# Taps zeroed after the filters' scaling, strips read in memory order, and the small groups' convolutions on two halves of the array

## The chip, the cores and the metric

The kernel runs on one core of a Trainium2 chip. The metric is device time in microseconds (us) of one execution; the time before is the median of three runs. The engines are TensorE (PE, with its weight loads shown apart as PEld), VectorE (DVE), ScalarE (ACT), GpSimd (POOL) and SyncE (SP, which issues DMAs).

## What is computed

`x` is (4, 128, 64, 64) fp32: four images of 128 channels. Cut to what matters here, the reference is:

```python
def layer0(x):                    # x + involution of group-normalised x
    n = group_norm(x, G=32)
    red = einsum('bchw,oc->bohw', n, w_reduce) + b_reduce      # 128 -> 32 channels
    ker = einsum('bohw,ko->bkhw', red, w_span) + b_span        # 8 groups x 49 taps a pixel
    # out[channel] = sum over 7x7 taps, dilation 2, of patch * the pixel's own kernel
    return x + (patches(n, K=7, dil=2) * ker).sum(taps)

def layer1(t):                    # t: (4, 4096 tokens, 128)
    t = t + window_attention(layer_norm(t), heads=4, window=64)
    u = layer_norm(t)
    for i, frac in enumerate((1, 2, 4, 8)):      # four experts, each on a prefix of the tokens
        xi = u[:, :T // frac]
        # 16 spectral filters phi: causal convolutions of xi, and of xi * (-1)^t,
        # each mixed by its 128 x 128 matrix M_phi; plus 3 autoregressive taps
        s_i = spectral(xi, sigma, phi, M_plus[i], M_minus[i]) + ar(M_u[i], xi)
    return t + sum(weight_i * s_i)               # weights: hard gumbel gate over the experts
```

## The kernel before

The kernel is one program for the five engines, a row of blocks with a barrier between them. Inside a block every engine runs its own list of instructions in the order in which the code writes it, and waits on semaphores (`wait_ge`, `then_inc`); no scheduler moves anything. The blocks are: an opening block (filter tables, gate, statistics of `X`), the convolution, a layer norm, the attention, a second layer norm, a frequency transform with the autoregressive taps, and the last stage, which does the spectral filtering.

**Opening block.** VectorE makes the table `wave`, finds the largest filter value (`phi_m`) and scales the filters into `h_n` (line 385, which raises `phi_scaled`). TensorE then multiplies `wave` with `h_n` into `psF` (line 302), ScalarE and VectorE copy the products out, VectorE works out the gate and at last takes 32 statistics of `X` (line 430). GpSimd meanwhile waits for `wave_ready` and zeroes parts of the filters' tile `filt_sb` (lines 271 to 273) and the whole of `taps` (line 274), the weights of the convolution's kernel matmuls that the next block fills in.

**Convolution.** A unit is one image and one of the four parities of row and column (the taps lie two pixels apart), 16 units in all. GpSimd, ScalarE and VectorE fill `strip` with the padded image: the tile is [128 channels, 2 slots, 8 blocks, 38 rows, 10 columns], 4 columns of a block being its own and 6 those of its neighbours or the border. For each unit TensorE runs `reduce` (line 600: 4 matmuls of 256 columns, 128 channels to 3 x 32 rows, fp32; the trace shows each as two passes), `kernels` (line 611, f16: the 49 taps of each of 8 groups of channels), `windows` (line 623: transposes) and `involve` (line 636: window times kernel). `reduce` of the next unit is run in the middle of a unit. Its input is an access pattern over `strip`, whose innermost step goes over the 8 blocks, 380 elements apart, and its result `psW` is contiguous; ScalarE adds the bias (line 677, into `red`) and VectorE takes the low part (line 782).

**Last stage.** The work falls into four groups by the distance between filter segments and input. `GROUPS` gives for each its first segment, segments, pieces of input, frequency bins of one chunk and its set of matrices:

```python
GROUPS = ((4, 4, 16, 4, 0), (2, 2, 8, 8, 1), (1, 1, 4, 16, 2), (0, 1, 2, 16, 3))
```

With 192 bins the groups have 48, 24, 12 and 12 chunks, two of them (slots `s` = 0, 1) being under way at a time. A chunk has 8 units. For a unit TensorE runs the convolutions over pieces (`conv`, line 1681: f16, 4, 8, 16 and 16 matmuls of 256, 128, 64 and 64 columns in groups 0 to 3) into one of two buffers of `psC`, and 12 matmuls of `mixdown` (line 1701, 256 columns each) of the chunk before. ScalarE takes the high f16 part of `psC` into `Y` (line 1778), VectorE the low part (line 1822), and only then may the convolution after the next write that buffer. The rows of a convolution's operands are 6 rows for each piece: 96 in group 0, 48, 24 and 12 in groups 1 to 3. In groups 1 to 3 the code before uses all 128 rows, those without data being zero:

```python
self.rows = 6 * self.pieces if n == 0 else P
```

The zeros are put there by GpSimd: three fills of `F` (line 1629), two of `area` ahead of group 1 (lines 1631 and 1633), and one of `area` at the end of group 0 and of group 1 (line 1656), each behind the group's last transposes (`t_mm`). TensorE and SP wait for them (`f_zero`, `u_zero`).

SP loads a chunk as soon as the last convolution of the chunk that used its slot is done (`c_mm`): four rows of each piece's input to `area` (line 1583), the filters to `F` (line 1584), and two more rows of the input by two transfers (line 1586). Groups 1 to 3 read the input from `ufreq1` to `ufreq3`, copies of the end of `ufreq` that GpSimd makes during group 0 by 24, 12 and 6 DMAs (line 1643), one a chunk. At the end of a group TensorE transposes the results (line 1714) and runs an inverse transform (line 1725), VectorE adds them to `xo` (line 1840), which SP has loaded from `spill`, and GpSimd stores `xo` and loads the next group's matrices `M` (line 1621).

Of the kernel before, what the change touches and what calls it, by code (L numbers as in the profile page):

```python
# [13 lines left out]
P = 128  # L14
B = 4
# [12 lines left out]
CR = 32  # L28
# [62 lines left out]
def program(nc, x, w_reduce, b_reduce, w_span, b_span, w_qkv, w_proj, b_proj,  # L91
# [12 lines left out]
    ufreq_of = [ufreq] + [nc.dram_tensor(f"ufreq{n}", [BINS, 4 * g[2] * PIECE], F16, kind="Internal").ap()  # L104
# [10 lines left out]
    with top:  # L115
# [39 lines left out]
        with st0:  # L155
# [51 lines left out]
            with nc.Block() as block:  # L207
# [36 lines left out]
                def _(pool):  # L244
# [28 lines left out]
                    nc.gpsimd.memset(zero_v[:, :, 0, 15 * VK * 2:], 0.0).then_inc(filt_zero, 1)  # L273
                    nc.gpsimd.memset(taps[:], 0.0).then_inc(tap_zero, 1)
# [160 lines left out]
        with st1:  # L435
# [67 lines left out]
            with nc.Block() as block:  # L503
# [67 lines left out]
                def _(pe):  # L571
# [22 lines left out]
                    def reduce(b, d):  # L594
# [897 lines left out]
        with st4:  # L1492
# [30 lines left out]
            f_zero = sem("f_zero")  # L1523
            u_taken = [sem(f"u_taken{n}") for n in range(1, len(GROUPS))]
            u_zero = sem("u_zero")
# [6 lines left out]
            class Group:  # L1532
                def __init__(self, n, chunk, item, loads):
# [7 lines left out]
                    self.rows = 6 * self.pieces if n == 0 else P  # L1541
# [19 lines left out]
            with nc.Block() as block:  # L1561
                @block.sync
                def _(sp):
                    def load(g, i, s, first=False):
# [15 lines left out]
                        u_bin = 4 * n * PIECE  # L1580
                        at = i * (g.bins * u_bin)
                        whole = ufreq_of[g.n].tensor
                        sp.dma_start(U[0:4 * n], bass.AP(whole, at, [[PIECE, 4 * n], [u_bin, g.bins], [1, PIECE]])).then_inc(u_in[s], 16)  # L1583
                        sp.dma_start(Fs[0:6 * n], bass.AP(filt_rows[g.n].tensor, i * (g.bins * 6 * n * run), [[run, 6 * n], [6 * n * run, g.bins], [1, run]])).then_inc(u_in[s], 16)  # L1584
                        for ri in range(2):
                            sp.dma_start(U[(4 + ri) * n:(5 + ri) * n], bass.AP(whole, at + 2 * ri * n * PIECE, [[PIECE, n], [u_bin, g.bins], [1, PIECE]])).then_inc(u_in[s], 16)  # L1586
# [278 lines left out]
```

## Time and profile before

| | |
|---|---|
| time before, median of 3 runs | 2743.22 us (2740.28 to 2743.84) |
| the profiled execution's own time | 2737.35 us |
| its span | 2735.6 us |
| PE busy | 2440.8 us (89%) |
| DVE busy | 1726.0 us (63%) |
| ACT busy | 1452.9 us (53%) |
| POOL busy | 487.5 us (18%) |

The span runs from the first to the last instruction that the profiler recorded; the time has a little more around it. "Busy" counts the time in which an engine runs an instruction; waits on semaphores and the issuing of DMAs don't count. A busy TensorE is not one at its peak: its matmuls are pipelined, so their durations overlap, and the busy time is the union. The line numbers L... in all rows are those of the kernel. In a row of groups, a matmul is listed as output <- weights, input, with rows * columns of the weights and the rows x columns that stream.

### The profile page before, as it was taken

What the parts mean: (1) busy time and instruction counts of PE and PEld (TensorE: products, weight loads), DVE (VectorE), ACT (ScalarE), POOL (GpSimd) and SP (SyncE); (2) the same over time, 40 slices, a digit from 0 to 9 for tenths busy, and PEclk for the clock granted to TensorE, in tenths of its full rate; (3) what the DMA queues carried; (4) which work ended last, traced back from release to release, by engine and by line L of the source; (5) the groups of instructions that cost most, each with busy time, mean ns of one, the idle gap of its engine ahead of it and who ended that gap; (6) DMA issues with size and microseconds to landing.
All of it is one profiled execution on the core that took longest, in us unless ns stands there. A gap on an engine that the chain in (4) does not pass through costs nothing.

```text
span 2735.6 us, 79196 instructions
## 1 busy us (share of the span) xinstructions
PE 2440.8 (89%) x34045; PEld 1945.4 (71%) x34045; DVE 1726.0 (63%) x2320; ACT 1452.9 (53%) x1834; POOL 487.5 (18%) x468
## 2 busy tenths in 40 slices
PE   3498899868997698699999999999899998999998
PEld 1386777745665444278888888888788887887887
DVE  6664655676888634467767667672666673664663
ACT  1033333466776305466666666663666663664663
POOL 3344435202331039510000000001100001000000
PEclk9599999999999999899999999999999999999999
DMA  5111111118000129844544554445334335443211
GB/s 204 32 35 50 35 50 35 42 46 235 5 3 2 57 114 357 294 115 106 117 109 102 117 112 99 117 84 156 66 57 68 67 56 116 61 55 87 31 27 38
DMA packets 173466, 243.46 MB, mean 89 GB/s; under 512 B 46309, under 2 KB 110151, under 8 KB 170503
## 3 DMA queue, kind: packets, MB, share of 16 engines
q1 hardware_dynamic: 160807, 184.70, 29.9%
q0 software_dynamic: 12448, 55.58, 6.4%
q8 instruction: 177, 2.90, 0.5%
q14 instruction: 34, 0.28, 0.0%
HBM read 176.21 MB, written 105.07 MB: 103 GB/s over the span
## 4 chain that ended last, share of the span: by engine, by line
PE 54%; DMA 2%; DVE 1%; ACT 1%; issue 0%; SPq 0%; POOL 0%; DVEq 0%; POOLq 0%
PE psZ L1701 37%; PE psC L1681 13%; PE psZ L1725 3%; DMA area<-ufreq 1%; DVE Y L1822 1%; PE psT L1714 1%; DMA xo<-spill 1%; ACT Y L1778 1%; SPq L1586 0%; SPq L1584 0%; POOL area L1656 0%; SPq L1583 0%; POOL out_x L1652 0%; ACT zT L1795 0%; ACT area L1787 0%
## 5 line engine op out<-in xcount | busy, mean ns | idle before, releaser
L1822 DVE SCALAR_TENSOR_TENSOR Y<-psC,scales,Y 128x1024 f16<-128x1024 f32 x768 | 977.3, 1283 | 448.7 <-ACT Y L1778 448.5
L1701 PE MATMUL psZ<-Y,M 128*128 128x256 f16 x9216 | 1169.0, 275 | 0.0
L1778 ACT ACTIVATE Y<-psC,scales 128x1024 f16<-128x1024 f32 (+2 forms) x864 | 879.6, 1020 | 503.8 <-PE psC L1681 473.4
L1701 PEld LDWEIGHTS psZ<-Y,M 128*128 128x128 f16 x9216 | 867.2, 96 | 148.7
L1681 PE MATMUL psC<-F,area 128*128 128x64 f16 (+2 forms) x6144 | 481.4, 223 | 48.8 <-DVE Y L1822 26.3
L1681 PEld LDWEIGHTS psC<-F,area 128*128 128x128 f16 (+1 forms) x6144 | 362.8, 99 | 115.9 <-DVE Y L1822 52.6
L683 ACT ACTIVATE win<-psX 100x1024 f32<-100x1024 f32 x128 | 131.0, 1023 | 218.1 <-PE psX L623 218.0
L790 DVE COPY wide<-psW 100x1024 f32<-100x1024 f32 x128 | 152.3, 1220 | 41.4 <-PE psW L611 40.1
L623 PE MATMUL psX<-weights,strip 128*100 128x128 f32 x1024 | 141.8, 283 | 24.0 <-issue 13.2
L623 PEld LDWEIGHTS psX<-weights,strip 128*100 128x100 f32 x1024 | 114.0, 134 | 37.2 <-issue 22.9
L1621 POOL DMA_DIRECT2D M<-mats x16 | 11.5, 723 | 654.7 <-PE psZ L1701 628.1
L1643 POOL DMA_DIRECT2D ufreq<-ufreq x42 | 21.1, 501 | 588.0 <-PE psC L1681 588.0
L611 PE MATMUL psW<-red,taps 98*100 98x64 f16 x2048 | 114.4, 214 | 2.5 <-DVE red L782 0.9
L1066 POOL TENSOR_SCALAR_AFFINE_SELECT shared<-shared 64x1024 f32<-64x1024 f32 x64 | 73.1, 1142 | 230.8 <-ACT shared L1180 228.8
L636 PEld LDWEIGHTS psM<-wide,win 100*32 100x32 f32 x8192 | 85.5, 111 | 36.1 <-issue 32.5
L636 PE MATMUL psM<-wide,win 100*32 100x32 f32 x8192 | 100.9, 200 | 10.6 <-DVE wide L790 5.6
L611 PEld LDWEIGHTS psW<-red,taps 98*100 98x100 f16 x2048 | 105.2, 130 | 6.9 <-issue 1.4
L1840 DVE TENSOR_TENSOR xo<-psZ,xo 128x256 f32<-128x256 f32 x64 | 27.2, 426 | 130.3 <-PE psZ L1725 113.4
L782 DVE SCALAR_TENSOR_TENSOR red<-psW,bred_n,red 32x1024 f16<-32x1024 f32 x16 | 20.5, 1281 | 130.7 <-ACT red L677 130.7
L1379 PE MATMUL psA<-XN,mu 128*128 128x512 f32 (+1 forms) x240 | 90.9, 539 | 10.8 <-DVE mu L1447 8.3
L1409 PE MATMUL psF<-shared 128*128 128x512 f32 x192 | 89.6, 602 | 11.5 <-DVE shared L1485 11.5
L548 POOL TENSOR_SCALAR strip<-X,dstat 128x224 f32<-128x224 f32 (+1 forms) x48 | 57.7, 1220 | 219.0 <-PE psX L623 210.3
(222 smaller groups left out, 2402.4 us busy)
## 6 DMA issues: line engine op xcount, KB each, us to landing
area<-ufreq SPq DMA_DIRECT2D x84, 512.0 KB
ufreq<-shared SPq DMA_DIRECT2D x48, 512.0 KB, 5.4
area<-ufreq SPq DMA_DIRECT2D x168, 128.0 KB
ufreq<-ufreq POOLq DMA_DIRECT2D x42, 512.0 KB, 4.3
filt_rows<-filt SPq DMA_DIRECT2D x12, 1152.0 KB
F<-filt_rows SPq DMA_DIRECT2D x48, 288.0 KB
X<-in_x SPq DMA_DIRECT2D x4, 2048.0 KB, 16.9
mats<-mt SPq DMA_DIRECT2D x16, 512.0 KB, 3.3
```

What stands on the lines that cost most here:

```text
L611: last = nc.tensor.matmul(psW[0:WINP, (cl + 1 + g) % 2, at * BLKS:(at + 1) * BLKS], taps[:, g, at], red[:, cl % 2, at * BLKS:(at + 1) * BL ...
L623: last = nc.tensor.transpose(psX[0:WINP, nb * P:(nb + 1) * P], flat[:, nb, 40 * r:40 * r + WINP], ident[:])
L636: last = nc.tensor.matmul(bank[32 * ct:32 * ct + 32, :, r % 2 * 4:r % 2 * 4 + 4, nb * 4:nb * 4 + 4], win[:, r % 2, nb, 32 * ct:32 * ct + 3 ...
L683: nc.scalar.activation(win[:, r % 2].rearrange("p n c -> p (n c)"), psX[0:WINP], ACT.Copy).then_inc(t_out, 1)
L790: nc.vector.tensor_copy(band[:, cl % 2, :, g], src).then_inc(w_out, 1)
L1379: last = nc.tensor.matmul(psA[:, t % 2, c0:c1], mu[:, ne - 1, a], XN[:, b, lo:lo + 2 * (c1 - c0) - 1:2], start=(a == 0), stop=(a == AR - 1))
L1409: last = nc.tensor.matmul(psF[:, f % 2, half], fwd[:, d * P:(d + 1) * P], uT[:, p % 2, half * CH:(half + 1) * CH], start=True, stop=True)
L1681: last = nc.tensor.matmul(psC[:, par, at:at + n], U[:, w, par, b], Fs[:, w, :, 1 - par:3 - par], start=True, stop=True, skip_group_check=True)
L1701: last = nc.tensor.matmul(psZ[:, s, 0:COLS], M[:, mh, kq], bass.AP(Y, first, [[8 * YP, P], [across, 2], [XS, 2], [2, XS // 2]]), start=(kq ...
L1725: last = nc.tensor.matmul(psZ[:, y % 2, 0:SEG], zT[:, y % 2, d * P:(d + 1) * P], inv[:, d], start=(d == 0), stop=(d == DB - 1), skip_group ...
L1778: nc.scalar.activation(dst, src, ACT.Copy, scale=scales[:, 0:1]).then_inc(y_hi, 1)
L1822: nc.vector.scalar_tensor_tensor(out=low, in0=src, scalar=scales[:, 0:1], in1=high, op0=ALU.mult, op1=ALU.subtract).then_inc(y_lo, 1)
```

## The change

Three edits are made at once.

1. **Opening block.** GpSimd waits for `phi_scaled`, which VectorE raises behind line 385, before it zeroes `taps`.
2. **`reduce`.** The input pattern over `strip` now has the 4 neighbouring columns innermost, then 8 rows (40 elements apart), then the 8 blocks (380 apart), which is the order in memory; the output is written through a rearranged pattern of `psW`, so that every element lands where it did. The 4 matmuls have 256 columns as before.
3. **Small groups.** In groups 1 to 3 the operands are put twice on the partitions: their 48, 24 or 12 rows start at partition 0 and again at partition 64. A unit's convolutions are split by bins: the first half uses the rows from 0 on, the second those from 64 on, in turn (`h` = 0, 1, 0, 1, ...). Only the rows with data are used, so the zero fills, `f_zero` and `u_zero` go. The copies `ufreq1` to `ufreq3` now hold all 6 rows of a piece, made by two DMAs a chunk instead of one, so SP loads a chunk by two transfers of the input and two of the filters. At the turn from group 1 to group 2 SP's second load waits for the last transposes (`t_mm`) instead of the fill. Numbers and columns of the matmuls stay as they were.

```diff
@@ opening block, GpSimd
                     nc.gpsimd.memset(zero_v[:, :, 0, 15 * VK * 2:], 0.0).then_inc(filt_zero, 1)
+                    pool.wait_ge(phi_scaled, 1)
                     nc.gpsimd.memset(taps[:], 0.0).then_inc(tap_zero, 1)
@@ convolution, TensorE: reduce
-                            src = bass.AP(strip, cl % 2 * (8 * GRID * 10) + (m + 3) * 10 + 3, [[16 * GRID * 10, P], [1, 4], [40, 8], [GRID * 10, 8]])
-                            last = nc.tensor.matmul(psW[0:3 * CR, cl % 2, m * 4 * BLKS:(m + 1) * 4 * BLKS], wrT[:], src,
+                            src = bass.AP(strip, cl % 2 * (8 * GRID * 10) + (m + 3) * 10 + 3, [[16 * GRID * 10, P], [GRID * 10, 8], [40, 8], [1, 4]])
+                            dst = psW[0:3 * CR, cl % 2, m * 4 * BLKS:(m + 1) * 4 * BLKS].rearrange("p (c r n) -> p n r c", c=4, r=8)
+                            last = nc.tensor.matmul(dst, wrT[:], src,
@@ last stage
-                    self.rows = 6 * self.pieces if n == 0 else P
+                    self.rows = 6 * self.pieces
+                    self.tiles = 1 if n == 0 else 2
@@ last stage, SP: load
-                        if first and g.n == 1:
-                            sp.wait_ge(u_zero, 2)
                         if first and g.n:
-                            sp.wait_ge(f_zero, g.n)
-                            sp.wait_ge(u_taken[g.n - 1], 16 * COPIES[g.n])
+                            sp.wait_ge(u_taken[g.n - 1], 32 * COPIES[g.n])
...
+                        if g.n:
+                            for h in range(2):
+                                rows = slice(64 * h, 64 * h + 6 * n)
+                                sp.dma_start(U[rows], bass.AP(ufreq_of[g.n].tensor, i * (g.bins * 6 * n * PIECE), [[PIECE, 6 * n], [6 * n * PIECE, g.bins], [1, PIECE]])).then_inc(u_in[s], 16)
+                                sp.dma_start(Fs[rows], bass.AP(filt_rows[g.n].tensor, i * (g.bins * 6 * n * run), [[run, 6 * n], [6 * n * run, g.bins], [1, run]])).then_inc(u_in[s], 16)
...
                         if g.n == 1:
-                            sp.wait_ge(u_zero, 4)
+                            sp.wait_ge(t_mm, g.item + g.items)
                             load(groups[2], 1, 1)
@@ last stage, GpSimd
-                    for n in range(1, len(GROUPS)):
-                        nc.gpsimd.memset(F[:, n], 0.0).then_inc(f_zero, 1)
-                    slots = area[:, 0:8192].rearrange("p (s h z) -> p s h z", s=2, h=2)
-                    nc.gpsimd.memset(slots[:, :, 1], 0.0).then_inc(u_zero, 1)
...
-                        if g.n < 2:
-                            pool.wait_ge(t_mm, g.item + g.items)
-                            nc.gpsimd.memset(area[:, (8192, 14336)[g.n]:(14336, 16384)[g.n]], 0.0).then_inc(u_zero, 1)
@@ last stage, TensorE: conv
-                        for wl in range(g.bins // 4):
-                            w = wg * (g.bins // 4) + wl
+                        per = g.bins // 4
+                        for wl in range(per // g.tiles):
                             for b in range(B):
-                                at = (wl * B + b) * n
-                                last = nc.tensor.matmul(psC[:, par, at:at + n], U[:, w, par, b], Fs[:, w, :, 1 - par:3 - par],
-                                                        start=True, stop=True, skip_group_check=True)
+                                for h in range(g.tiles):
+                                    rows = slice(64 * h, 64 * h + g.rows)
...
+                                    of = h * (per // g.tiles) + wl
+                                    w, at = wg * per + of, (of * B + b) * n
+                                    last = nc.tensor.matmul(psC[:, par, at:at + n], U[:, w, par, b], Fs[:, w, :, 1 - par:3 - par],
+                                                            start=True, stop=True, skip_group_check=True)
```

Three places show how instructions move; the line numbers are those of either kernel. The first is GpSimd's list at the end of the opening block. Before:

```order
L267 MEMSET eps_col 128x1
L271 MEMSET filt_sb 96x8x768 [waits wave_ready]
L272 MEMSET filt_sb 96x8x672
L273 MEMSET filt_sb 96x8x96
L274 MEMSET taps 98x12800
L207 UNCONDITIONAL_BRANCH
```

And with the change:

```order
L267 MEMSET eps_col 128x1
L271 MEMSET filt_sb 96x8x768 [waits wave_ready]
L272 MEMSET filt_sb 96x8x672
L273 MEMSET filt_sb 96x8x96
L275 MEMSET taps 98x12800 [waits phi_scaled]
L207 UNCONDITIONAL_BRANCH
```

The fill of `taps` keeps its place as the block's last instruction of GpSimd and has a wait of its own.

The second is GpSimd's list in the last stage, from the copies on (`M<-mats` loads the next group's matrices). Before:

```order
L1629 MEMSET F 128x3072 x3
L1631 MEMSET area 128x2x2048
L1633 MEMSET area 32x2x2048 [waits u_zero]
L1643 DMA ufreq<-ufreq 32x8192 [waits c_mm] x24
L1643 DMA ufreq<-ufreq 64x4096 [waits c_mm] x12
L1643 DMA ufreq<-ufreq 128x2048 [waits c_mm] x6
L1621 DMA M<-mats 128x2x1024 [waits m_used] x4
L1652 DMA out_x<-xo 128x512 [waits o_added] x16
L1656 MEMSET area 128x6144 [waits t_mm]
L1621 DMA M<-mats 128x2x1024 [waits m_used] x4
L1652 DMA out_x<-xo 128x512 [waits o_added] x8
L1656 MEMSET area 128x2048 [waits t_mm]
```

And the end of it with the change:

```order
L1642 DMA ufreq<-ufreq 32x4x2048 [waits c_mm]
L1644 DMA ufreq<-ufreq 32x2x2048
L1627 DMA M<-mats 128x2x1024 [waits m_used] x4
L1653 DMA out_x<-xo 128x512 [waits o_added] x16
L1627 DMA M<-mats 128x2x1024 [waits m_used] x4
L1653 DMA out_x<-xo 128x512 [waits o_added] x8
```

All fills are gone from the list, those ahead of the copies too, and each copy has become two DMAs.

The third is SP's load of one chunk in group 1's loop. Before:

```order
L1583 ISA [waits c_mm]
L1583 DMA area<-ufreq 32x8x1024
L1584 ISA
L1584 DMA F<-filt_rows 48x8x192
L1586 DMA area<-ufreq 8x8x1024
L1586 ISA
L1586 DMA area<-ufreq 8x8x1024
```

And with the change:

```order
L1583 ISA [waits c_mm]
L1583 DMA area<-ufreq 48x8x1024
L1584 ISA
L1584 DMA F<-filt_rows 48x8x192
L1583 DMA area<-ufreq 48x8x1024
L1584 DMA F<-filt_rows 48x8x192
```

Four DMAs stay four, but each of the two transfers of the input takes all 48 rows, and the filters are fetched twice. On TensorE the order of the instructions is the same before and after; what changes is the rows of the array that a convolution uses and the pattern that `reduce` reads and writes.

## Rows read from the trace of the kernel before

**Rows 1.** Windows by stage: us; PE, PEld, DVE, ACT, POOL busy; clock; DMA, GB/s.

```profile
88.00:520.00 432.00, 379.67 (x10839) 311.59 (x10840) 253.34 (x324) 140.59 (x138) 191.43 (x199) 0.93 0.14 41
...
1922.00:2268.00 346.00, 339.15 (x3688) 293.65 (x3689) 241.47 (x190) 228.58 (x259) 5.22 (x1) 0.98 0.36 60
```

**Rows 2.** Timeline of the opening block: start us, us, engine, line, what.

```profile
25.32 4.58 POOL L272 MEMSET filt_sb<- 96x5376 f16 x1
...
26.45 0.95 DVE L378 TENSOR_REDUCE phi_m<-h_raw 128x1 f32<-128x768 f32 x1 [6.35 <-DMA h_raw<-in_L_ffn_phi]
...
27.85 1.94 SPq L221 DMA_DIRECT2D X<-in_x  x4
...
29.21 12.48 DVE L385 TENSOR_SCALAR h_n<-h_raw,phi_m 128x768 f32<-128x768 f32 x1
...
30.52 10.77 POOL L274 MEMSET taps<- 98x12800 f16 x1
...
41.75 18.43 PE L302 MATMUL psF<-h_n,wave 128*96 128x384 f32 x48 [12.97 <-DVE h_n L385]
...
68.65 19.09 DVE L430 BATCH_NORM_STATS2 bn<-X 128x6 f32<-128x512 f32 x32
```

**Rows 3.** Tile `X` until 120 us: from issue to landing of its four loads.

```profile
DMA to landing us min/median/max: 10.3/16.9/24.4
```

**Rows 4.** Groups by shape: xcount | busy us, mean ns | idle before.

```profile
L600 PE MATMUL psW<-strip,wrT 128*96 128x256 f32 x128 | 61.7, 638 | 5.0 <-POOL strip L548 4.9
...
L1725 PE MATMUL psZ<-inv,zT 128*128 128x256 f32 x384 | 93.3, 381 | 2.0 <-ACT zT L1795 1.1 <-DVE xo L1840 0.9
...
L1379 PE MATMUL psA<-XN,mu 128*128 128x256 f32 x96 | 25.1, 412 | 8.3 <-DVE mu L1447 8.3
...
L1701 PE MATMUL psZ<-Y,M 128*128 128x256 f16 x9216 | 1169.0, 275 | 0.0
```

**Rows 5.** Timeline of a unit in group 1.

```profile
2101.08 0.61 PE L1681 MATMUL psC<-F,area 128*128 128x128 f16 x8
...
2101.52 1.52 PE L1701 MATMUL psZ<-Y,M 128*128 128x256 f16 x12
...
2102.89 0.61 PE L1681 MATMUL psC<-F,area 128*128 128x128 f16 x8
```

**Rows 6.** Timeline of a unit in group 2, TensorE alone.

```profile
2336.77 0.63 PE L1681 MATMUL psC<-F,area 128*128 128x64 f16 x16
...
2337.23 1.52 PE L1701 MATMUL psZ<-Y,M 128*128 128x256 f16 x12
```

**Rows 7.** Timeline of the attention stage, TensorE alone.

```profile
782.52 1.02 PE L1148 MATMUL psG<-shared,weights 128*128 128x512 f32 x2
...
783.38 1.04 PE L1121 MATMUL psT<-weights,shared 128*128 128x128 f32 x8
...
784.25 1.02 PE L1084 MATMUL psQ<-XN,weights 128*128 128x512 f32 x2
...
785.21 1.15 PE L1096 MATMUL psG<-weights,XN 128*64 128x64 f32 x32
...
786.29 1.10 PE L1136 MATMUL psT<-shared 64*32 64x64 f32 x64
...
787.32 0.91 PE L1110 MATMUL psS<-shared 32*64 32x64 f32 x64
```

**Rows 8.** Windows over one load in group 2 (columns as in rows 1).

```profile
2405.00:2410.00 5.00, 5.00 (x81) 4.24 (x80) 3.38 (x3) 3.52 (x7) 0.00 (x0) 1.00 0.96 118
...
2410.00:2419.00 9.00, 9.00 (x141) 7.95 (x140) 6.16 (x6) 5.50 (x5) 0.00 (x0) 1.00 0.27 30
```

**Rows 9.** Timeline of the turn from group 1 to 2.

```profile
2288.85 0.76 DVE L1840 TENSOR_TENSOR xo<-psZ,xo 128x256 f32<-128x256 f32 x2 [16.86 <-DMA xo<-spill]
...
2315.12 1.09 PE L1681 MATMUL psC<-F,area 128*128 128x64 f16 x32 [3.37 <-POOL area L1656]
...
2331.21 0.98 PE L1681 MATMUL psC<-F,area 128*128 128x64 f16 x15 [3.44 <-DMA area<-ufreq]
```

More of the change, by code:

```diff
@@ L103, in program @@
                  for n, g in enumerate(GROUPS)]
-    ufreq_of = [ufreq] + [nc.dram_tensor(f"ufreq{n}", [BINS, 4 * g[2] * PIECE], F16, kind="Internal").ap()
+    ufreq_of = [ufreq] + [nc.dram_tensor(f"ufreq{n}", [BINS, 6 * g[2] * PIECE], F16, kind="Internal").ap()
                           for n, g in enumerate(GROUPS) if n]
@@ L1522, in program @@
             stored = [sem(f"stored{n}") for n in range(4)]
-            f_zero = sem("f_zero")
             u_taken = [sem(f"u_taken{n}") for n in range(1, len(GROUPS))]
-            u_zero = sem("u_zero")
             UNITS = 8
@@ L1579, in load @@
                         n = g.pieces
[L1580 to L1586, printed above, removed]
+                        if g.n:
[3 more added lines that the diff above has]
+                                sp.dma_start(Fs[rows], bass.AP(filt_rows[g.n].tensor, i * (g.bins * 6 * n * run), [[run, 6 * n], [6 * n * run, g.bins], [1, run]])).then_inc(u_in[s], 16)
+                        else:
+                            u_bin = 4 * n * PIECE
+                            at = i * (g.bins * u_bin)
+                            sp.dma_start(U[0:4 * n], bass.AP(ufreq.tensor, at, [[PIECE, 4 * n], [u_bin, g.bins], [1, PIECE]])).then_inc(u_in[s], 16)
+                            sp.dma_start(Fs[0:6 * n], bass.AP(filt_rows[0].tensor, i * (g.bins * 6 * n * run), [[run, 6 * n], [6 * n * run, g.bins], [1, run]])).then_inc(u_in[s], 16)
+                            for ri in range(2):
+                                sp.dma_start(U[(4 + ri) * n:(5 + ri) * n], bass.AP(ufreq.tensor, at + 2 * ri * n * PIECE, [[PIECE, n], [u_bin, g.bins], [1, PIECE]])).then_inc(u_in[s], 16)
                     def load_x(t, g):
@@ L1625, in _ @@
                     load_matrices(groups[0])
-                    for n in range(1, len(GROUPS)):
-                        nc.gpsimd.memset(F[:, n], 0.0).then_inc(f_zero, 1)
-                    slots = area[:, 0:8192].rearrange("p (s h z) -> p s h z", s=2, h=2)
-                    nc.gpsimd.memset(slots[:, :, 1], 0.0).then_inc(u_zero, 1)
-                    pool.wait_ge(u_zero, 1)
-                    nc.gpsimd.memset(slots[96:P, :, 0], 0.0).then_inc(u_zero, 1)
                     turn = 2
@@ L1638, in _ @@
                         width = groups[n].pieces * PIECE
-                        rows = 4 * BINS // COPIES[n]
+                        bins = BINS // COPIES[n]
                         for part in range(COPIES[n]):
+                            src, dst = part * bins * U_BIN + U_HL - width, part * bins * 6 * width
                             pool.wait_ge(c_mm, UNITS * turn)
                             turn += 1
-                            pool.dma_start(bass.AP(ufreq_of[n].tensor, part * rows * width, [[width, rows], [1, width]]),
-                                           bass.AP(ufreq.tensor, part * rows * U_HL + U_HL - width, [[U_HL, rows], [1, width]])).then_inc(u_taken[n - 1], 16)
+                            pool.dma_start(bass.AP(ufreq_of[n].tensor, dst, [[6 * width, bins], [width, 4], [1, width]]),
+                                           bass.AP(ufreq.tensor, src, [[U_BIN, bins], [U_HL, 4], [1, width]])).then_inc(u_taken[n - 1], 16)
+                            pool.dma_start(bass.AP(ufreq_of[n].tensor, dst + 4 * width, [[6 * width, bins], [width, 2], [1, width]]),
+                                           bass.AP(ufreq.tensor, src, [[U_BIN, bins], [U_RI, 2], [1, width]])).then_inc(u_taken[n - 1], 16)
                     for g in groups:
```

7 lines of the change are left out of this document (2 added, 5 removed).

## The prediction

> **What bounds the kernel now.** I read the windows by stage first. In the convolution stage (88 to 520 us) and in the steady part of group 1 of the last stage (1922 to 2268 us) TensorE is busy 88% and 98% of the time, while VectorE and ScalarE stay at 70% or less [rows 1]; groups 2 and 3 look the same. So time comes off only where TensorE's own work shrinks or where TensorE stands and waits. The opening block is the other kind: a chain over several engines sets its end. I followed that chain in the timeline [rows 2]. The scaling of the filters (line 385, VectorE, 768 elements) takes 12.48 us and ends at 41.69, 0.4 us after GpSimd's zeroing of `taps` ends at 41.29. A reduction over as many elements takes 0.95 us beside another GpSimd zeroing [rows 2], so it is this scaling that is held, and the zeroing of `taps` is what holds it. Behind it wait the filters' matmuls (41.75), the filters' copies, the gate's small operations and at last the 32 statistics of `X` on VectorE, which end at 87.74, the block's end.
>
> **Taps zeroed after the scaling.** The new wait stands in front of the last instruction of GpSimd in this block, so nothing queues behind it. GpSimd finishes the filters' zeroing just before 30.52 [rows 2]; then VectorE gets its turn and needs the 0.4 us which it took after the release. The scaling then ends near 31.0 instead of 41.69: 10.7 us earlier. The zeroing runs from there to about 42, beside subtractions that read PSUM, which like the reduction I expect not to be held; `taps` is first written in the next block. Two things could eat the gain. The statistics need `X`, which lands at most 24.4 us after its issue [rows 3], issued from 27.85 to 29.8 [rows 2], so by 54.2; they would start at 68.65 - 10.7 = 58.0, after that. The other is the first filter products' own pace, which an earlier start may change by a us or two. **-10.7, from -8 to -11.**
>
> **Strips read in memory order.** The 64 reductions appear as 128 fp32 passes of 256 columns, at 61.7 us busy: 0.482 us a pass [rows 4]. The inverse transform's passes of the same 256 columns, read without a gap, cost 93.3/384 = 0.243 us, and the passes that read every second fp32 of `XN` cost 25.1/96 = 0.261 [rows 4]. The old read jumps 1520 bytes at every column; the new one takes runs of four neighbours. The nearest row is the read of every second element, so I take 0.261: 128 x (0.482 - 0.261) = 28.3 us, at best 30.6 us with 0.243. TensorE is the stage's bound, ScalarE's bias copy and VectorE's subtraction follow the reduction and move forward with it, so all of it should reach the end. The price is that PSUM is now written at jumps of 256 bytes, column by column; no matmul in this trace does that. Its lower bound is nothing. The upper is that a broken write costs what the broken read costs now, 0.482, and the gain is zero. For the lower one speaks that the f16 mixing matmuls write and accumulate 256 columns in 1169/9216 = 0.127 us [rows 4], so PSUM takes a column in 0.5 ns, and an fp32 pass brings one in 0.95 ns: even a write at half that speed would just keep up. I take nothing. **-28, from -30.6 to 0.** The Trainium skill (Advanced Engine Details and Errata, Memory Cachelines) says the opposite of PSUM: its lines hold two fp32 values, and any pattern that isn't contiguous slows matmuls significantly. By that rule this term would be zero or a loss; it is a rival below.
>
> **Small groups on two halves of the array.** In groups 1 to 3 a unit is a set of convolutions and then 12 mixing matmuls: in group 1, 0.44 us for 8 matmuls of 128 columns and 1.37 for the mixing, 1.81 in all [rows 5]; in group 2, 0.46 for 16 matmuls of 64 columns [rows 6]; group 3 has the shapes of group 2. There are 23, 11 and 11 steady chunks of 8 units: 184, 88 and 88, 360 units. If two halves work side by side, the convolutions take half: 0.22 and 0.23 less a unit. That tiles do run side by side is visible in the attention stage [rows 7]: a 64-column fp32 pass alone is 0.055 us (half of 0.87/8), but 32 passes in two tiles take 1.08 us (0.034 each) and 64 passes in four tiles 1.03 us (0.016 each).
>
> But the same rows price the change of tiling. Two 512-column passes take 0.86 us ahead of another full-array matmul (782.52 to 783.38) and 0.96 ahead of a tiled one (784.25 to 785.21): 0.10 us to leave a tiling. The two tiled runs are longer than their passes explain (32 x 0.0275 = 0.88, 64 x 0.0138 = 0.88) by 0.20 and 0.15, which holds that and the first weights, loaded with nothing to hide them. The mixing uses the full array, so the new kernel changes tiling twice in every unit: at least 2 x 0.10, at most 2 x 0.20. A convolution's f16 weights load within its 0.029 us (0.46/16), so little comes on top of the 0.10: I take 0.24. The saving of 0.22 to 0.23 is gone: +0.02 a unit in group 1, +0.01 in groups 2 and 3, 184 x 0.02 + 176 x 0.01 = **+5 us, from -9 (0.20) to +64 (0.40).** TensorE stays the bound, so shorter waits for VectorE give nothing. Each group's first chunk has convolutions alone and no changes; VectorE and ScalarE pace it. I give it 1 us each, **-3**.
>
> **Loads, copies and fills.** Each load now fetches its rows twice, whole. In group 2 the old load moves 5 us at 118 GB/s and then 9 us at 30 GB/s, with 0.27 of the DMA engines busy [rows 8]: the second stretch is the two narrow transfers of 4 rows each, which are gone. The new one moves some 1.7 MB through transfers of 24 rows instead of 16; at 118 GB/s that is 14 us, at 1.5 times that 9.5. A load is issued when a chunk's last convolution is done and wanted a chunk and a mixing later, 8 x 1.81 + 1.37 = 15.9 us. It stays hidden, by 2 us at the worse rate. Group 1's rows are twice as many, group 3's bytes half. The copies into the small groups' arrays grow by half and stay under group 0's units. The zero fills of `F` and `area` go; those early in group 0 delay nobody. But at the turn from group 1 to 2 TensorE waits 3.37 us for the fill of `area` and, one chunk later, 3.44 us for the load issued behind that fill [rows 9]. Both waits go, since the load now follows the last transposes: **-6.8**, from -8 to -3 if the doubled load is late. The loads ahead of `xo` at this turn, for which VectorE waits until 2288.85 [rows 9], I count as equal.
>
> **The sum.** -10.7 - 28.3 + 5 - 3 - 6.8 = -43.8. The profiled execution took 2737.35 us (span 2735.6 and 1.75 around it) and would take 2694. It lies 5.9 us under the median of the runs, 2743.22, so the median I predict is 2743 - 44 = 2699, say **2700 us**.
>
> **Rivals.**
> - *Broken PSUM writes are as dear as broken reads.* The reductions stay at 0.482 and the term of 28 is lost: 2700 + 28 = 2728. For it: no row shows such a write. Against: the headroom of two above. The page named above would give this time or a later one.
> - *The halves don't overlap* (slower than before). Weights of all 128 columns are loaded for each half; no row shows that with tiles, all tiled rows have 32 or 64 columns of weights. If a half waits for the other, the convolutions keep 0.44 to 0.46 and every unit pays 0.24 for the changes: 360 x 0.24 = 86 instead of +5 - 3, so 2700 + 84 = 2784. It decides from 0.13 us a unit on, where the loss eats the other 46. Against: the two- and four-tile runs do overlap.
> - *Each change of tiling costs 0.20*: +64 instead of +5, 2759.
> - *No drain between full rows and half rows*: all tiled rows also differ in columns. Then 360 x 0.22 = 80 us come off instead of 5 put on, 2615.
> - *The order of zeroing changes nothing*, since something else holds the scaling: 2711. Its end 0.4 us after the zeroing's speaks against it.
>
> **How the numbers follow.** The forecast has 0.57, dear PSUM writes 0.17, serial halves 0.11, dear changes 0.05, free changes 0.06, the first edit idle 0.04. A range from 2684 (loose ends of the forecast: -9 in the units, -2 of the reads and the turn, some us of the runs' spread) to 2735 (the second case with a little loss) leaves out the two dear cases and the free one, 0.22. The forecast's own range is 2684 to 2715. 0.2% (5.5 us) is about what can be told from no change. Faster 0.80, same 0.05 (mixtures near zero), slower 0.15.
>
> **What would show it.** Line 386 at about 0.4 us of its own work and the block's end near 77; the reduction at 0.24 to 0.27 us a pass and the stage 28 us shorter; in group 1 convolutions of 0.22 us with about 0.1 us lost at either side, and a unit of 1.80 to 1.85; no wait for `area`'s fill at the turn to group 2. The prediction is wrong if the pass of the reduction stays above 0.4 us, if the unit falls below 1.7 or rises above 1.9, or if TensorE waits for loads within groups.

## The result and the profile after

The changed kernel takes 2699.98 us, median of 4 runs (2694.93 to 2708.11), where the kernel before took 2743.53 beside it: ratio 0.9849, 95% interval 0.9836 to 0.9862. The forecast was 2700. That the median was met to the microsecond says little: the terms below missed by up to 9 us, with both signs.

The profiled execution took 2701.1 us (span 2699.3), 36.3 less than the one of before (span 2735.6). Divided at the first start or the last end of a line in both traces, the difference lies here (us, worked out from the timelines):

```
stretch, up to                                 before     after    difference
opening block, to the convolution's first matmul  88.06     76.94    -11.1
convolution, to its last matmul                  447.72    428.34    -19.4
norms, attention, frequency transform            618.68    621.17     +2.5
group 0 with its end                             766.03    766.19     +0.2
group 1, to its first transpose                  363.35    363.06     -0.3
turn, to group 2's first convolution              31.28     32.57     +1.3
group 2 with its end                             206.18    200.95     -5.2
group 3, to the last inverse transform           203.38    199.98     -3.4
rest                                              10.92     10.11     -0.8
```

The third stretch holds no edit. Over the 14 traces of this study it lasted from 612.7 to 622.7 us, so single executions differ by some us without a reason in the code; a term of a few us is better read in its own stretch than in the total.

Read the stages first, as in [rows 1]. The windows of the changed kernel over the convolution and over group 1's steady part (us; busy us of PE, PEld, DVE, ACT, POOL; TensorE's clock; DMA share, GB/s):

```profile
77.00:505.00 428.00, 368.29 (x11394) 319.19 (x11398) 259.35 (x333) 147.45 (x145) 198.34 (x207) 0.94 0.15 43
1894.00:2240.00 346.00, 333.84 (x3690) 238.66 (x3691) 241.54 (x190) 228.08 (x259) 0.01 (x1) 0.98 0.89 120
```

TensorE is still the busiest engine in both. What stands out is the DMA share in group 1: 0.89 instead of 0.36 [rows 1].

The timeline of the changed kernel's opening block, against [rows 2]:

```profile
25.31 4.58 POOL L272 MEMSET filt_sb<- 96x5376 f16 x1
...
29.24 1.06 DVE L386 TENSOR_SCALAR h_n<-h_raw,phi_m 128x768 f32<-128x768 f32 x1
...
29.83 1.14 POOL L273 MEMSET filt_sb<- 96x768 f16 x1
...
30.36 18.71 PE L303 MATMUL psF<-h_n,wave 128*96 128x384 f32 x48 [1.54 <-DVE h_n L386]
...
30.92 10.76 POOL L275 MEMSET taps<- 98x12800 f16 x1
```

In the kernel before, the fill in between was:

```profile
29.84 0.73 POOL L273 MEMSET filt_sb<- 96x768 f16 x1
```

The scaling takes 1.06 us instead of 12.48. It ends 0.41 us after GpSimd's fill of line 272 (25.31 + 4.58 = 29.89), one fill earlier than forecast: it gets in ahead of the fill of line 273, which takes 1.14 us instead of 0.73, longer by just these 0.41. In the kernel before, the scaling had been waiting since 29.21 as well, and two fills (29.84 and 30.52) went ahead of it. All 11 traces with the new wait show the first order, the three without it the second. So it matters that no further fill is queued behind that of line 273; why it does is not shown.

The reduction in the groups by shape of the changed kernel, and the inverse transform, against [rows 4]:

```profile
L603 PE MATMUL psW<-strip,wrT 128*96 128x256 f32 x128 | 38.8, 449 | 5.0 <-POOL strip L549 4.9
...
L1724 PE MATMUL psZ<-inv,zT 128*128 128x256 f32 x384 | 94.7, 385 | 5.1 <-DVE xo L1839 4.0 <-ACT zT L1794 1.1
```

38.8/128 is 0.303 us a pass: between the 0.482 of before and the forecast 0.261. The second row's idle time has grown from 2.0 to 5.1 us; 4.0 of it are now waits for VectorE's adding to `xo` (0.9 before).

A unit of group 1 in the changed kernel's timeline (TensorE), against [rows 5], and a unit of group 2, against [rows 6]:

```profile
2101.28 0.40 PE L1680 MATMUL psC<-F,area 48*128 48x128 f16 x8
2101.61 1.54 PE L1700 MATMUL psZ<-Y,M 128*128 128x256 f16 x12
2103.08 0.40 PE L1680 MATMUL psC<-F,area 48*128 48x128 f16 x8
```

```profile
2331.48 0.41 PE L1680 MATMUL psC<-F,area 24*128 24x64 f16 x16
2331.82 1.53 PE L1700 MATMUL psZ<-Y,M 128*128 128x256 f16 x12
2333.28 0.41 PE L1680 MATMUL psC<-F,area 24*128 24x64 f16 x16
```

Start to start the convolutions take 0.33 us instead of 0.44, the mixing 1.47 instead of 1.37: 0.10 us is lost at either side, and the unit is where it was, 1.80.

The turn from group 1 to 2 in the changed kernel's timeline, against [rows 9]:

```profile
2255.70 0.87 PE L1713 MATMUL psT<-weights,area 128*128 128x128 f32 x6 [0.72 <-ACT area L1786]
...
2263.76 0.76 DVE L1839 TENSOR_TENSOR xo<-psZ,xo 128x256 f32<-128x256 f32 x2 [20.00 <-DMA xo<-spill]
...
2264.33 1.93 PE L1724 MATMUL psZ<-inv,zT 128*128 128x256 f32 x6 [3.98 <-DVE xo L1839]
...
2288.27 0.64 PE L1680 MATMUL psC<-F,area 24*128 24x64 f16 x32
```

The wait of 3.37 us for the fill is gone: group 2's first convolution follows the last inverse transform. But VectorE now waits for `xo` until 8.1 us behind the first transpose (before: 2288.85 against 2283.84, 5.0 us), and TensorE waits 3.98 us for VectorE.

### The profile page after: what moved, and what is told of

It is laid out like the page before. It is cut to its first block, busy times and chain, and to the rows that moved or that the text cites. A ratio compares the mean times of both kernels' runs of the same rounds, so it can differ in the third digit from the quotient of the medians.

```text
span 2699.3 us, 79140 instructions
## 1 busy us (share of the span) xinstructions
PE 2404.0 (89%) x34045; PEld 1839.4 (68%) x34045; DVE 1713.6 (63%) x2320; ACT 1451.2 (54%) x1834; POOL 490.5 (18%) x503
## 4 chain that ended last, share of the span: by engine, by line
PE 53%; DMA 3%; DVE 1%; ACT 1%; SPq 0%; issue 0%; POOL 0%; DVEq 0%; POOLq 0%
PE psZ L1700 38%; PE psC L1680 11%; PE psZ L1724 3%; DMA F<-filt_rows 2%; DVE Y L1821 1%; DMA xo<-spill 1%; PE psT L1713 1%; ACT Y L1777 1%; DMA area<-ufreq 0%; SPq L1583 0%; SPq L1584 0%; ACT zT L1794 0%; ACT area L1786 0%; SPq L1591 0%; POOL out_x L1653 0%
## 5 line engine op out<-in xcount | busy, mean ns | idle before, releaser
L1680 PE MATMUL psC<-F,area 96*128 96x256 f16 (+3 forms) x6144 | 394.1, 221 | 52.7 <-DVE Y L1821 33.4
L1680 PEld LDWEIGHTS psC<-F,area 96*128 96x128 f16 (+3 forms) x6144 | 247.3, 96 | 177.8 <-issue 76.3
L1724 PE MATMUL psZ<-inv,zT 128*128 128x256 f32 x384 | 94.7, 385 | 5.1 <-DVE xo L1839 4.0
L1488 DVE TENSOR_TENSOR shared<-psF,shared 128x1024 f16<-128x1024 f32 x48 | 58.8, 1225 | 57.5 <-ACT shared L1441 57.5
```

Of the source, the lines that this page charges most:

```text
L1680: last = nc.tensor.matmul(psC[:, par, at:at + n], U[:, w, par, b], Fs[:, w, :, 1 - par:3 - par], start=True, stop=True, skip_group_check=True)
L1724: last = nc.tensor.matmul(psZ[:, y % 2, 0:SEG], zT[:, y % 2, d * P:(d + 1) * P], inv[:, d], start=(d == 0), stop=(d == DB - 1), skip_group ...
```

## The experiments

**One edit at a time.** Each is the kernel before with one of the three edits of the diff.

> The kernel before with the first edit alone: GpSimd waits for the filters' scaling before it zeroes taps. In the profile of the changed kernel the opening block ended 11.1 us earlier, its scaling took 1.06 us instead of 12.48. If that shift reaches the end of the program, the time is 2743.5 - 11 = 2732.5 us, between 2729 and 2736. Rival: a later block takes the 11 us back (the barrier behind the opening block is followed by a block whose loads were not issued earlier), then 2743.

> The kernel before with the second edit alone: reduce reads its strips in memory order and writes PSUM through the rearranged pattern. The changed kernel's profile shows 38.8 us of reductions instead of 61.7 and a convolution stage that is 19.4 us shorter. If the stage's gain is that of this edit, the time is 2743.5 - 19 to 23 = 2720 to 2725. Rival: the stage was shortened by the earlier zeroing as well, then 2730 or more; second rival: the difference of the stage and of the reductions (3.5 us) is only the spread of one execution, then 2720.

> The kernel before with the third edit alone: small groups on two halves, with its loads, copies and without fills. From the two profiles: group 1 -0.3 us, turn to group 2 +1.3, group 2 -5.3, group 3 -3.4, together -7.7, so 2736 (2732 to 2739). Rival, the terms as forecast (+5 - 3 - 6.8): 2738.7. Second rival: the doubled loads, which keep the DMA engines 0.85 busy in group 1 instead of 0.36, cost as much in some executions as the edit brings; then 2741 to 2746 and a wider spread.

Beside 2739.57 us of before: taps 2727.50 (ratio 0.9953, 0.994 to 0.9965), strips 2718.56 (0.9929, 0.9915 to 0.9943), halves 2731.98 (0.9962, 0.9948 to 0.9975). The expected times were reckoned from 2743.5, so the differences are what can be compared: 12.1, 21.0 and 7.6 us. All three edits bring something, and the product of the ratios, 0.9845, is the whole change's 0.9849 within its interval: nothing shows the edits disturbing each other. The taps' gain reaches the end in full (12.1 us by the medians; the opening block is 11.6 shorter in this run's trace). In the strips' trace the convolution, from its first reduction to its last matmul, takes 408.4 us against 426.3; in the trace with the taps' edit alone 426.3 again. So that stage's gain is the strips' own. The halves' 7.6 us are what the stages of the two profiles add up to (7.6), not the zero of the second rival.

**Who pays for the reduction: the write or the read.** Two variants of the changed kernel: one with the write made contiguous, one with the old read kept.

```diff
-                            dst = psW[0:3 * CR, cl % 2, m * 4 * BLKS:(m + 1) * 4 * BLKS].rearrange("p (c r n) -> p n r c", c=4, r=8)
-                            last = nc.tensor.matmul(dst, wrT[:], src,
+                            last = nc.tensor.matmul(psW[0:3 * CR, cl % 2, m * 4 * BLKS:(m + 1) * 4 * BLKS], wrT[:], src,
```

> The changed kernel, but reduce writes PSUM contiguously: its columns come out in another order, so the convolution's kernels belong to other pixels; no instruction is added or left out. In the changed kernel a pass of the reduction starts 0.275 us after the one before, in the kernel before 0.460, while the inverse transform's passes of 256 columns without a gap start 0.216 apart. If the jumps in PSUM cost the rest (0.059), a pass takes 0.216 to 0.235 here and the reductions some 31 us busy. If reading runs of four costs it, it stays at 0.27 to 0.28 and 38.8 us busy.

```diff
-                            src = bass.AP(strip, cl % 2 * (8 * GRID * 10) + (m + 3) * 10 + 3, [[16 * GRID * 10, P], [GRID * 10, 8], [40, 8], [1, 4]])
+                            src = bass.AP(strip, cl % 2 * (8 * GRID * 10) + (m + 3) * 10 + 3, [[16 * GRID * 10, P], [1, 4], [40, 8], [GRID * 10, 8]])
```

> The changed kernel, but reduce reads its strips in the old order and still writes PSUM at jumps of 256 bytes: the columns come out in another order, so kernels belong to other pixels; no instruction is added or left out. Read and write together: if the slower of the two sets the pace, a pass starts 0.46 us after the one before, as in the kernel before. If each adds its own cost, 0.46 + 0.06 = 0.52. If the write at jumps alone were as dear as the old read (the rival of the prediction), it could not have been 0.275 in the changed kernel; this run would then show 0.46 as well and the straight write decides.

The groups by shape of the straight write:

```profile
L602 PE MATMUL psW<-strip,wrT 128*96 128x256 f32 x128 | 39.0, 451 | 4.9 <-POOL strip L549 4.9
```

And of the old read with the new write:

```profile
L603 PE MATMUL psW<-strip,wrT 128*96 128x256 f32 x128 | 61.8, 639 | 4.9 <-POOL strip L549 4.9
```

39.0 against 38.8 and 61.8 against 61.7: the write has no share in it, at either pace (0.275 us and 0.460 from the start of a pass to that of the next, as with the other write). Of the two, the read alone sets the price. The times were 2706.62 and 2716.31, one execution each.

**What in the read costs.** Three variants, each the straight write with another pattern over `strip` (runs of 8, runs of 2, aligned runs of 4, in this order); starts and steps are in elements of 4 bytes.

```diff
-src = bass.AP(strip, cl % 2 * (8 * GRID * 10) + (m + 3) * 10 + 3, [[16 * GRID * 10, P], [GRID * 10, 8], [40, 8], [1, 4]])
+src = bass.AP(strip, cl % 2 * (8 * GRID * 10) + (m + 3) * 10 + 3, [[16 * GRID * 10, P], [GRID * 10, 8], [80, 4], [1, 8]])
+src = bass.AP(strip, cl % 2 * (8 * GRID * 10) + (m + 3) * 10 + 3, [[16 * GRID * 10, P], [GRID * 10, 8], [20, 16], [1, 2]])
+src = bass.AP(strip, cl % 2 * (8 * GRID * 10) + ((m + 3) * 10 + 2) // 4 * 4, [[16 * GRID * 10, P], [GRID * 10, 8], [40, 8], [1, 4]])
```

> As the straight write, but reduce reads runs of 8 neighbours, 32 of them, from other places of the strip (so its values belong to other pixels). With 256 jumps a pass starts 0.460 us after the one before, with 64 jumps 0.275, without jumps (the inverse transform's passes) 0.216. If each jump costs the same, 0.9 ns, 32 jumps give 0.216 + 0.029 = 0.245. If what counts is that a run does not fill or misses a line of memory, or that any jump at all makes the pass slow, it stays near 0.275.

> The same with runs of 2 neighbours, 128 of them (values from other pixels again). By 0.9 ns a jump: 0.216 + 0.117 = 0.333 us from pass to pass. If a run costs by the lines of memory that it touches, and pairs that start at an odd element touch two, it is up to 0.460.

> As the straight write with runs of 4, but each run starts at a multiple of 16 bytes within the strip instead of 4, 8 or 12 bytes behind one (values from other pixels). By jumps alone nothing changes: 0.275 us. If the cost is that a run crosses a border of 16 bytes, the passes fall towards 0.216.

The groups by shape of the runs of 8:

```profile
L602 PE MATMUL psW<-strip,wrT 128*96 128x256 f32 x128 | 35.3, 420 | 4.9 <-POOL strip L549 4.9
```

Of the runs of 2:

```profile
L602 PE MATMUL psW<-strip,wrT 128*96 128x256 f32 x128 | 49.8, 541 | 5.0 <-POOL strip L549 4.9
```

And of the aligned runs of 4:

```profile
L602 PE MATMUL psW<-strip,wrT 128*96 128x256 f32 x128 | 32.8, 401 | 5.0 <-POOL strip L549 4.9
```

From pass to pass (mean of the seven steps in a group of eight, each step's median taken) that is 0.244, 0.347 and 0.226 us; the times, one execution each, were 2689.03, 2703.53 and 2690.70. The first step of a group is longer than the others, by 0.07 us with the reads in memory order and by 0.035 with the old one; the others are 0.216 in the aligned run, the inverse transform's, 0.234 in the runs of 8, 0.265 in the changed kernel and 0.455 in the kernel before. **64 jumps cost nothing in the aligned run, and 64 in the changed kernel cost 0.05.** So a fixed price for each jump falls, though the runs of 8 came out at just the 0.245 that it gave; between these two kernels, crossing a border of 16 bytes is what costs. (Runs of the changed kernel start 4 or 12 bytes behind a border; the 8 of the expectation doesn't occur.)

What fits all five patterns is the number of 16-byte pieces of `strip` that a pass touches at a jump or a crossing. Runs that start one or three elements behind a border touch 2 pieces as fours and 3 as eights: 128 and 96 a pass; the aligned fours touch 64, the old read 256. The runs of 2 show two cases in one kernel: those of even `m` start one element behind a border and stay inside (128 pieces), those of odd `m` straddle one (256). Their steps, read in order from the trace, are 0.33, 0.27 | 0.43, 0.44 | 0.28, 0.26 | 0.43: the same number of jumps, and 0.27 or 0.43 by the pieces alone. In all, 64, 96, 128 and 256 pieces give 0.216, 0.234, 0.265 to 0.27 and 0.43 to 0.455: an added piece costs 0.6 ns at first and 1.5 at last. Pieces that follow each other in memory cost next to nothing: the read of every second element [rows 4] takes some 128 of them in a step of 0.227. That the count of pieces is the cause is a reading of these few points, not a shown rule: how far apart the pieces lie was not varied by itself.

The Trainium skill (Advanced Engine Details and Errata, Memory Cachelines) gives SBUF lines of 16 bytes and wants at least two accesses on a line. The size agrees with these passes; two accesses were not enough here where each pair is a jump away (0.27 against 0.216). What the Trainium skill says there of PSUM, that any pattern that isn't contiguous slows matmuls, the straight write contradicts for fp32 passes of 0.265 us; whether it would show in passes of 0.216 was not tried.

**One half only.** Do the halves overlap, and what does a change of rows cost?

```diff
-                                    rows = slice(64 * h, 64 * h + g.rows)
+                                    rows = slice(0, g.rows)
```

> The changed kernel, but all convolutions of groups 1 to 3 use the rows from partition 0 on, none the second half (which is loaded all the same): same result, same number of matmuls, same changes between half and full rows, nothing to overlap. If the halves do run side by side and a change costs 0.10 us, a unit grows from 1.80 to 1.37 + 0.44 + 0.20 = 2.01 us, 360 units give +76 us and the time is 2776. If the halves did not overlap in the changed kernel (and the change of rows were nearly free), the unit stays at 1.80 and the time at 2700.

The timeline of a unit of group 2 (TensorE) there:

```profile
2442.00 0.64 PE L1680 MATMUL psC<-F,area 24*128 24x64 f16 x16
2442.57 1.53 PE L1700 MATMUL psZ<-Y,M 128*128 128x256 f16 x12
2444.03 0.64 PE L1680 MATMUL psC<-F,area 24*128 24x64 f16 x16
```

The convolutions take 0.57 us instead of 0.34, the mixing 1.46 as in the changed kernel. The median unit is 2.017 us in group 1 (changed: 1.797, before: 1.807) and 2.033 in groups 2 and 3 (1.807, 1.827). So the overlap is worth the full 0.22 to 0.23 us, the two changes of rows cost 0.21, and they cost it without the second half too. Units explain 184 x 0.220 + 176 x 0.226 = 80 us; the time was 2798.77, some 20 more than the 2776 expected. It is one execution. Windows over the start of group 2 show where from (us, PE busy, clock, DMA share, GB/s):

```profile
2321.00:2345.00 24.00, 16.72 (x220) 0.61 0.71 149
2345.00:2370.00 25.00, 25.00 (x194) 0.50 0.36 72
2370.00:2400.00 30.00, 30.00 (x373) 0.88 0.35 67
```

And of the changed kernel there:

```profile
2288.00:2312.00 24.00, 14.99 (x280) 0.72 0.74 160
2312.00:2337.00 25.00, 24.65 (x376) 1.00 0.54 105
2337.00:2367.00 30.00, 29.57 (x466) 1.00 0.63 120
```

In both the clock is low while the first chunk's convolutions wait for VectorE. With two halves it is back at 1.00 in the window behind; with one half TensorE stays at 0.50, that is 1.2 GHz, for all of the next 25 us although it is busy throughout. Group 3 shows the same (0.58 over 2575 to 2600, against 0.97 over 2506 to 2531 in the changed kernel), group 1 with its 48 rows less of it (0.90 over 1905 to 1930, against 0.97). In the kernel before, with all rows, the same places of groups 2 and 3 show 1.00.

**The `xo` loads ahead of group 2's load.**

```diff
+                        early = 4 if g.n == 1 else 0
+                        for t in range(g.item // 2, g.item // 2 + early):
+                            load_x(t, g)
                         if g.n < 3:
                             load(groups[g.n + 1], 0, 0, True)
...
-                        for t in range(g.item // 2, (g.item + g.items) // 2):
+                        for t in range(g.item // 2 + early, (g.item + g.items) // 2):
                             load_x(t, g)
```

> The changed kernel, with the first four loads of xo for group 1's end issued ahead of the load for group 2. In the changed kernel VectorE waits for xo until 8.1 us after the first transposes and TensorE 3.98 us for VectorE; the inverse transform of 16 items takes 32.6 us where 8 items take 13.7 without a wait. If the place in SP's queue is the cause, the turn shrinks to 27 to 28 us, 5 to 6 us off: 2700 - 5 = 2695. Rival: the DMA engines are full there whatever the order, so that the load for group 2 comes late instead; then the wait moves to the first convolutions of group 2 and the time stays at 2700.

2690.98 us (ratio to before 0.9832, 0.9811 to 0.9853). From the first transposes to the last inverse transform the turn takes 26.7 us instead of 32.6, no wait for `xo` is left in it, and group 2's first convolution doesn't wait for its load either:

```profile
2249.65 0.42 DVE L1842 TENSOR_TENSOR xo<-psZ,xo 128x256 f32<-128x256 f32 x1 [14.68 <-PE psZ L1727]
...
2273.59 0.64 PE L1683 MATMUL psC<-F,area 24*128 24x64 f16 x32
```

So the place in SP's queue was the cause, and 5.9 us come back in that stretch. In the time the gain isn't clear of noise: the interval overlaps that of the changed kernel (0.9836 to 0.9862).

**Only the border of `strip` zeroed.** The same hold of VectorE by GpSimd stands once more in the next block. The changed kernel:

```profile
77.42 5.17 POOL L525 MEMSET strip<- 128x6080 f32 x1
...
78.39 4.27 DVE L727 TENSOR_SCALAR wide<-wr_raw,rnorm 96x128 f32<-96x128 f32 x1
```

```diff
-                    nc.gpsimd.memset(strip[:], 0.0).then_inc(frame, 1)
+                    nc.gpsimd.memset(strip[:, :, :, 0:3], 0.0).then_inc(frame, 1)
+                    nc.gpsimd.memset(strip[:, :, :, 35:GRID], 0.0).then_inc(frame, 1)
+                    nc.gpsimd.memset(strip[:, :, 0, 3:35, 0:3], 0.0).then_inc(frame, 1)
+                    nc.gpsimd.memset(strip[:, :, 7, 3:35, 7:10], 0.0).then_inc(frame, 1)
...
```

> The changed kernel, with GpSimd zeroing only the border of strip at the start of the convolution block (four small fills instead of one of 5.17 us); the inner part is written by the strips anyway. There VectorE's scaling of 96x128 fp32 took 4.27 us until 82.66, when that fill ended (82.6). If a GpSimd fill holds VectorE's scaling as in the opening block, it now ends before 80 and the block's first reduction (98.5) comes 2 to 4 us earlier: 2700 - 3 = 2697. Rival: the scaling waits for something else there, then it ends at 82.7 as before and the time stays.

In this kernel's timeline:

```profile
76.85 0.29 POOL L527 MEMSET strip<- 128x192 f32 x1
76.95 0.48 DVE L730 TENSOR_SCALAR wide<-wr_raw,rnorm 96x128 f32<-96x128 f32 x1
...
93.22 1.99 PE L606 MATMUL psW<-strip,wrT 128*96 128x256 f32 x4 [4.88 <-POOL strip L552]
```

The scaling takes 0.48 us instead of 4.27, and the first reduction comes at 93.2 instead of 98.5; the opening block itself was 1.4 us shorter in this execution, so about 4 us are the edit's. 2689.19 us, ratio 0.9822 (0.9801 to 0.9844), again not clear of the changed kernel's interval.

**Both together.**

> The changed kernel with both further edits: xo's first four loads ahead of group 2's load, and only the border of strip zeroed. Alone they took 5.9 us off the turn (32.6 to 26.7) and 5.3 us off the way to the first reduction (98.5 to 93.2). They lie in different blocks, so they should add: 2700 - 11 = 2689, that is 0.9796 of the kernel before by the profiles; by the medians of their own runs (2691 and 2689) rather 2682 to 2685. If one of the two gains was spread alone, it is 2690 or more.

2687.75 us where before took 2736.98: ratio 0.9823 (0.9809 to 0.9837). In its trace both gains stand (turn 26.7 us, first reduction at 93.8). It is 1.8% under the kernel before, not told apart from either edit alone. Whether the two add in the time stays open: either alone had as good a ratio within its interval, the expected 0.9796 lies below this interval, and in the trace of both the stretch without any edit (norms to frequency transform) took 622.6 us, 10 more than in the trace with the `xo` loads alone.

## Why the prediction came out right, step by step

**Taps: right.** -11.1 us in the block for a forecast of -10.7, -11.6 with the edit alone. The mechanism stands: these scalings by VectorE don't run beside a big GpSimd fill; they end 0.4 us after it in the opening block (fills of 10.77 and 4.58 us) and 0.07 us after it over `strip` (5.17 us). With the fill moved or cut down they take 1.06 and 0.48 us. "Then VectorE gets its turn" came one fill earlier than the prediction had it (30.30 instead of 31.0). The reduction beside another fill is not held (0.95 us), and neither are the subtractions that read PSUM (0.59 us beside the fill of `taps`, and 0.59 in the kernel before, where no fill runs beside them). The Trainium skill (SBUF — State Buffer, SBUF: two separate sides) calls it an exclusive lock on a port pair, held for a whole instruction; the traces agree with the hold, and show no more of the ports.

**Strips: the mechanism right, the size off.** The step that failed is the choice of the row: "The nearest row is the read of every second element, so I take 0.261". It measured 0.303, 22.9 us instead of 28.3 in the passes. The read of every second element touches as many 16-byte pieces, but one after the other; the new read jumps, and by starting one or three elements behind a border each run touches two pieces. By alignment, not by its jumps, it costs 0.05 us a pass more than a straight one. "I take nothing" for the write was right, and the rival of dear PSUM writes falls.

A second miss is in "all of it should reach the end". Of 22.9 us, 19.4 came off the stage. That some is lost holds in the other traces too, how much does not: from the first reduction to the last matmul the four traces with the old read took 425.5 to 427.4 us, the seven with the new one 405.0 to 411.2, by the means 18.6 less. Its TensorE was idle 448.0 - 392.5 = 55.5 us before and 428.0 - 368.3 = 59.7 after, over windows that span the stage. The waits of TensorE before, over that stage (us in all, times, longest):

```profile
PE psM L636 <- issue: 4.4, 6, 1.2
...
PE psW L611 <- issue: 0.7, 2, 0.4
```

And in the changed kernel:

```profile
PE psM L639 <- issue: 6.1, 9, 1.4
...
PE psW L614 <- issue: 2.4, 7, 0.7
```

3.4 of the 4.2 us more of idle time are time in which TensorE waited for nothing that the profile shows. That it was its instructions that came no faster is likely but only argued; no run here shows it.

**Halves: near zero as forecast, a little better.** "I take 0.24" for the two changes of rows; they cost 0.21, close to the lower bound of 0.20 from the attention stage [rows 7]. So a unit is not 0.01 to 0.02 longer but 0.010 and 0.020 shorter: -184 x 0.010 - 176 x 0.020 = -5.4 us instead of +5. The rivals of serial halves, of dear changes and of free changes all fall with the run on one half: overlap 0.22, changes 0.21.

**Loads.** "It stays hidden" failed in group 1, by 2.7 us. Waits of TensorE there in the changed kernel (us in all, times, longest):

```profile
PE psC L1680 <- DMA F<-filt_rows: 2.7, 4, 1.7
```

The kernel before has none there. TensorE waiting for loads within groups was one of the prediction's own signs of being wrong, and it came up: at 120 GB/s with the DMA engines 0.89 busy, group 1's doubled load comes late at times. All ten traces with both halves in use show such waits, 1.2 to 5.1 us in all. At the turn, "The loads ahead of `xo` ... I count as equal" failed: the doubled load of group 2 stands before them in SP's queue, and the stretch from the first transposes to the last inverse transform grew from 27.9 to 32.6 us. That ate the 3.37 us of the removed fill. The wait of 3.44 us for the late second load went too, but only about 1.5 of it came off: to its first steady unit group 2 took 16.9 us instead of 19.8, 2.9 less, while groups 1 and 3, which had no such wait, took 1.3 and 1.5 less. Forecast -6.8, measured +1.3 at the turn, about -1.5 behind it and +2.7 in group 1.

**The sum.** -10.7, -28.3 and +5 - 3 - 6.8 stand against -11.1, -19.4 and -7.6 in the traces. The strips brought 9 us less by the stage (21.0 by the medians of that edit alone) and the third edit 3 us more, since shorter units and first chunks outweighed what the loads cost; the profiled pair differs by 36.3, the medians by 43.6, and the three edits' own medians add to 40.7. The interval of the ratio, 37.9 to 45.0 us, holds the forecast of 43.8. That some 40 us come off was foreseen for the right reasons in the main; that the median met 2700 to the microsecond is luck, since terms missed both ways and single executions differ by more.

## What to carry to other kernels

When an fp32 operand streams into TensorE, look at where its runs begin, not only at how long they are: runs of four that begin on 16 bytes were as fast as a straight read. A big GpSimd fill belongs where VectorE has no scaling to do, or shrinks to the part that nothing else writes. Splitting the array pays only while what overlaps is larger than the two changes around it, and loads that grow for it should stand in the queue behind the small ones that an engine waits for first.

## What was not expected of the hardware

Jumps of 256 bytes in PSUM cost an fp32 pass nothing (39.0 against 38.8 us), while 64 jumps in SBUF cost 0.05 us or nothing, by alignment. And with one half alone in use TensorE came back from 0.50 of its clock much later than with both halves (the starts of groups 2 and 3, above); that is one execution, and what made the difference was not tried further.
